# Node layers of a graph network: the vector path's two weight products joined into one

### What is the reference?

```python
S = agg[:, :2 * F] @ (W1_s / np.sqrt(2 * F))
V = jnp.einsum('nmi,mc->nci', agg[:, 2 * F:8 * F].reshape(n, 2 * F, 3), W1_v) / np.sqrt(2 * F)
S = shifted_softplus(S)
S = S @ (W2_s / np.sqrt(C))
V = jnp.einsum('nci,cd->ndi', V, W2_v) / np.sqrt(C)
return jnp.concatenate([S, V.reshape(n, 3 * C)], axis=1)
...
x = x + _L0_gnn_ref(_layernorm(x, axis=-1), ...)
x = x + _L0_ffn_ref(_layernorm(x, axis=-1)[None], L0_ffn_w_up, L0_ffn_w_down)[0]
x = x + _L1_gnn_ref(_layernorm(x, axis=-1), ...)     # begins with layernorm(x) @ weight
x = x + _L1_ffn_ref(...)
```

### Which lines change?

The product of the two scaled vector weights, `w12`, is formed once on TensorE, from `w1v` transposed and `w2v`, with two copies on ScalarE. The first layer then does the scalars only (two products of 128 columns; the two of 384 columns go), and its copy on ScalarE is 128 wide instead of 512. The second layer takes the vectors straight from `agg`, six products of 128 columns a tile in place of three, and one for the scalars as before. The vectors of the batch's first two tiles are put ahead of the wait for softplus.

```diff
@@ -1014,6 +1014,8 @@
         agg = m.sb("agg", [P, TB, 2 * D])
         w1s = m.sb("w1s", [P, 2, P])
         w1v = m.sb("w1v", [P, 2, P])
+        w1v_t = m.sb("w1v_t", [P, 2, P])
+        w12 = m.sb("w12", [P, 2, P])
         w2s = m.sb("w2s", [P, P])
         w2v = m.sb("w2v", [P, P])
         qup = m.sb("qup", [P, 4, FF], BF16)
@@ -1025,7 +1027,7 @@
         wsum = m.sb("wsum", [P, 8])
         soft = m.sb("soft", [P, TB, P])
 
-        sT = agg[:, :, 0:D].rearrange("p j (k n) -> p j k n", k=4)
+        sT = agg[:, :, 0:P]
         xn = m.sb("xn", [P, TB, D])
         xp = m.sb("xp", [P, TB, D])
 
@@ -1056,7 +1058,8 @@
         totals = m.sem("totals")
         first_ok = m.primed("first_ok")
         soft_ok = m.sem("soft_ok")
-        vT_ok = m.primed("vT_ok")
+        joined = m.sem("joined")
+        sT_taken = m.primed("sT_taken")
         sT_ok = m.primed("sT_ok")
         second_ok = m.primed("second_ok")
         x1_ok = m.primed("x1_ok")
@@ -1133,6 +1136,14 @@
             pe.wait_ge(measured, 1)
             nc.tensor.matmul(ps_1[:, 0, 0:2], onesf[:], wsum[:, 0:2], start=True, stop=True).then_inc(totals, 1)
             pe.wait_ge(scaled, 1)
+            for k in range(2):
+                mm = nc.tensor.transpose(ps_t[:, k * P:(k + 1) * P], w1v[:, k, :], ident)
+            mm.then_inc(joined, 1)
+            pe.wait_ge(scaled, 2)
+            for k in range(2):
+                mm = nc.tensor.matmul(ps_o[:, 0, k * P:(k + 1) * P], w1v_t[:, k, :], w2v[:], start=True, stop=True)
+            mm.then_inc(joined, 1)
+            pe.wait_ge(scaled, 3)
             pe.wait_ge(ternary, 1)
 
             def project(i, n):
@@ -1160,23 +1171,23 @@
 
                 t, b = i * TB + j, j % 2
                 pe.wait_ge(agg_in[j], 16 * i + 16)
-                pe.wait_ge(vT_ok, ONE + i * TB + (j - 1 if j else 0))
+                pe.wait_ge(sT_taken, ONE + i * TB + (j - 1 if j else 0))
                 for k in range(2):
-                    nc.tensor.matmul(ps_1[:, b, 0:P], w1s[:, k, :], agg[:, j, k * D:k * D + P],
-                                     start=(k == 0), stop=(k == 1), skip_group_check=True)
-                for k in range(2):
-                    mm = nc.tensor.matmul(ps_1[:, b, P:], w1v[:, k, :], agg[:, j, k * D + P:(k + 1) * D],
+                    mm = nc.tensor.matmul(ps_1[:, b, 0:P], w1s[:, k, :], agg[:, j, k * D:k * D + P],
                                           start=(k == 0), stop=(k == 1), skip_group_check=True)
                 mm.then_inc(first_ok, 1)
 
-            def back(i, j):
-
-                t = i * TB
-                pe.wait_ge(x1_ok, ONE + t + (j - 1 if j else 0))
-                for k in range(4):
-                    mm = nc.tensor.matmul(ps_2[:, j % 2, k * P:(k + 1) * P], sT[:, j, k, :],
-                                          (w2s if k == 0 else w2v)[:], start=True, stop=True)
-                mm.then_inc(second_ok, 1)
+            def back_vectors(i, j):
+
+                pe.wait_ge(x1_ok, ONE + i * TB + (j - 1 if j else 0))
+                for c in range(1, 4):
+                    for k in range(2):
+                        nc.tensor.matmul(ps_2[:, j % 2, c * P:(c + 1) * P], agg[:, j, k * D + c * P:k * D + (c + 1) * P],
+                                         w12[:, k, :], start=(k == 0), stop=(k == 1), skip_group_check=True)
+
+            def back_scalars(i, j):
+                nc.tensor.matmul(ps_2[:, j % 2, 0:P], sT[:, j, :], w2s[:], start=True, stop=True,
+                                 skip_group_check=True).then_inc(second_ok, 1)
 
             def turn_codes(i, j, parts, ready):
                 b = j % 2
@@ -1202,16 +1213,20 @@
                 mm.then_inc(down_ok, 1)
 
             def batch(i, first, last):
+                pe.wait_ge(x2_ok, ONE + i * TB)
+                for j in range(2):
+                    back_vectors(i, j)
                 pe.wait_ge(sT_ok, ONE + i + 1)
-                pe.wait_ge(x2_ok, ONE + i * TB)
                 for j in range(TB):
-                    back(i, j)
+                    if j >= 2:
+                        back_vectors(i, j)
+                    back_scalars(i, j)
                     if not first:
                         project(i - 1, j)
                 if not first:
                     for n in range(IN_BACK, IN_BACK + IN_NORM):
                         project(i - 1, n)
-                pe.wait_ge(vT_ok, ONE + (i + 1) * TB)
+                pe.wait_ge(sT_taken, ONE + (i + 1) * TB)
                 for j in range(TB):
                     turn_codes(i, j, 4, q_ok)
                     if not first:
@@ -1240,9 +1255,13 @@
         def _(act):
             act.wait_ge(w_in, 16 * 7)
             nc.scalar.mul(w1s[:], w1s[:], float(1 / np.sqrt(2 * P)))
+            nc.scalar.mul(w2s[:], w2s[:], float(1 / np.sqrt(P)))
             nc.scalar.mul(w1v[:], w1v[:], float(1 / np.sqrt(2 * P)))
-            nc.scalar.mul(w2s[:], w2s[:], float(1 / np.sqrt(P)))
             nc.scalar.mul(w2v[:], w2v[:], float(1 / np.sqrt(P))).then_inc(scaled, 1)
+            act.wait_ge(joined, 1)
+            nc.scalar.copy(w1v_t[:], ps_t[:, 0:2 * P].rearrange("p (k n) -> p k n", k=2)).then_inc(scaled, 1)
+            act.wait_ge(joined, 2)
+            nc.scalar.copy(w12[:], ps_o[:, 0, 0:2 * P].rearrange("p (k n) -> p k n", k=2)).then_inc(scaled, 1)
             act.wait_ge(ternary, 1)
             link = Link(act, link_a)
 
@@ -1263,12 +1282,12 @@
 
             def take_first(i, j):
                 act.wait_ge(first_ok, ONE + i * TB + j + 1)
-                nc.scalar.copy(sT[:, j], ps_1[:, j % 2, :].rearrange("p (k n) -> p k n", k=4)).then_inc(vT_ok, 1)
+                nc.scalar.copy(sT[:, j], ps_1[:, j % 2, 0:P]).then_inc(sT_taken, 1)
 
             def softplus(i):
                 act.wait_ge(sT_ok, ONE + i)
-                act.wait_ge(vT_ok, ONE + (i + 1) * TB)
-                link(nc.scalar.activation(soft[:], sT[:, :, 0, :], ACT.Abs))
+                act.wait_ge(sT_taken, ONE + (i + 1) * TB)
+                link(nc.scalar.activation(soft[:], sT, ACT.Abs))
                 link(nc.scalar.activation(soft[:], soft[:], ACT.Exp, scale=-1.0))
                 nc.scalar.activation(soft[:], soft[:], ACT.Ln, bias=half[:], scale=0.5).then_inc(soft_ok, 1)
 
@@ -1364,7 +1383,7 @@
                     norms.tile(dve, j, a)
 
                 dve.wait_ge(soft_ok, i + 1)
-                nc.vector.scalar_tensor_tensor(out=sT[:, :, 0, :], in0=sT[:, :, 0, :], scalar=0.0, in1=soft[:],
+                nc.vector.scalar_tensor_tensor(out=sT, in0=sT, scalar=0.0, in1=soft[:],
                                                op0=ALU.max, op1=ALU.add).then_inc(sT_ok, 1)
                 for j in range(TB):
                     add_graph(j)
```

### What does the profiler show before the change?

One profiled execution on the slowest core, in us unless ns is written; L12 is line 12 of the kernel. 1 busy time (PEld: TensorE's weight loads), 2 busy tenths in 40 slices (PEclk: granted clock), 3 DMA queues, 4 the chain that ended last, 5 costly groups with the idle time before them and its releaser, 6 DMA issues. The chain is left out here.

```text
span 5753.0 us, 104181 instructions
## 1 busy us (share of the span) xinstructions
PE 4855.7 (84%) x25138; PEld 3308.1 (58%) x25139; DVE 3880.5 (67%) x7233; ACT 2662.3 (46%) x6623; POOL 3334.1 (58%) x3663
## 2 busy tenths in 40 slices
PE   0789999979999999999999668877777777663998
PEld 0344455548888888888888544432222222363776
DVE  8987566647888888888888577755555555454554
ACT  0677777766666666666666423320000000021333
POOL 1577777767777776777776300007777777433433
PEclk7899999999999999999999888879999999855999
DMA  6555677767777777877777712217777777854776
GB/s 259 215 209 223 242 269 279 272 230 252 252 253 255 251 256 250 256 251 252 252 255 247 259 65 77 77 59 208 208 209 208 208 209 209 189 191 151 135 134 116
DMA packets 412007, 1207.12 MB, mean 210 GB/s; under 512 B 83292, under 2 KB 96816, under 8 KB 411184
## 3 DMA queue, kind: packets, MB, share of 16 engines
q0 software_dynamic: 227488, 725.83, 41.6%
q10 hardware_dynamic: 63360, 234.32, 12.9%
q1 hardware_dynamic: 121104, 246.36, 11.9%
HBM read 819.38 MB, written 386.87 MB: 210 GB/s over the span
## 5 line engine op out<-in xcount | busy, mean ns | idle before, releaser
L1469 POOL DMA_INDIRECT p_got<-table_b,p_index x880 | 837.6, 952 | 909.6 <-ACT p_index L1459 633.8
L831 POOL DMA_INDIRECT p_got<-table_a,p_words x880 | 929.2, 1056 | 570.8 <-DMA p_words<-rows 274.2
L1497 PE MATMUL p_ps_a<-p_got,p_hot 128*128 128x512 f32 x1760 | 834.2, 619 | 308.3 <-DMA p_got<-table_b,p_index 212.8
L368 POOL DMA_INDIRECT rows<-p_stage,p_index x784 | 807.7, 1030 | 411.8 <-issue 338.7
L859 PEld LDWEIGHTS p_ps_a<-p_hot,p_m 128*128 128x128 f32 x5280 | 729.2, 192 | 232.6 <-issue 0.9
L894 ACT ACTIVATE p_hot<-p_hot,p_words 128x128 f32<-128x128 f32 x2640 | 820.1, 389 | 14.4
L392 PE MATMUL p_ps_w<-p_wf,p_h 128*128 128x512 f32 x1568 | 821.5, 605 | 0.0
L944 DVE SCALAR_TENSOR_TENSOR p_sums<-p_sums,edge_keep,p_ps_a 128x1024 f32 x441 | 564.5, 1280 | 350.5 <-PE p_ps_a L862 350.5
L1497 PEld LDWEIGHTS p_ps_a<-p_got,p_hot 128*128 128x128 f32 x1760 | 326.2, 195 | 816.0 <-issue 750.1
L862 PE MATMUL p_ps_a<-p_hot,p_m 128*128 128x128 f32 x5280 | 734.6, 276 | 0.0
L859 PE MATMUL p_ps_a<-p_hot,p_m 128*128 128x128 f32 x5280 | 732.2, 275 | 0.0
(11 more groups left out here) (328 smaller groups left out, 7597.4 us busy)
## 6 DMA issues: line engine op xcount, KB each, us to landing
p_words<-rows ACTq DMA_DIRECT2D x440, 520.0 KB, 4.0
rows<-p_zeros SPq DMA_DIRECT2D x98, 520.0 KB, 2.9
p5b_rows<-moe SPq DMA_DIRECT2D x112, 256.0 KB, 3.4
agg<-p_sums SPq DMA_DIRECT2D x49, 512.0 KB, 4.4
p_agg<-agg SPq DMA_DIRECT2D x49, 512.0 KB, 4.7
p_got<-table_a,p_words POOLq DMA_INDIRECT x880
p_got<-table_b,p_index POOLq DMA_INDIRECT x880, 3.7
p_feat<-in_edges SPq DMA_DIRECT2D x98, 128.0 KB, 2.5
```

Of the source, the lines that this page charges most:

```text
L368: nc.gpsimd.indirect_dma_start(out=io["rows"], out_offset=bass.IndirectOffsetOnAxis(ap=index[:, k, c:c + 1], axis=0), in_=stage[:, k, c, : ...
L831: nc.gpsimd.indirect_dma_start(out=got[:, u, c, :], out_offset=None, in_=io["table_a"], in_offset=bass.IndirectOffsetOnAxis(ap=words[:, u, ...
L1469: nc.gpsimd.indirect_dma_start(out=got[:, k, c, :], out_offset=None, in_=io["table_b"], in_offset=bass.IndirectOffsetOnAxis(ap=index[:, k, ...
L1497: nc.tensor.matmul(ps_a[:, g, :], hot[:, u % 2, c, :], got[:, u, c, :], start=(c % 2 == 0), stop=(c % 2 == 1)).then_inc(spent, 1)
```

### What were the times without the change?

| what | before |
|---|---|
| median of 3 runs | 5758.9 us (5758.62 to 5760.22) |
| the profiled execution | 5754.8 us, span 5753.0 us |
| TensorE matmul busy, whole span | 4855.7 us (84%) |
| VectorE busy, whole span | 3880.5 us (67%) |
| ScalarE busy, whole span | 2662.3 us (46%) |
| one second layer, 3457.5 to 3474.6 us: TensorE / VectorE busy, granted clock | 15.69 / 11.83 of 17.10 us, 0.78 |
| one down phase, 3502 to 3521 us: TensorE / VectorE busy, granted clock | 15.69 / 13.00 of 19.00 us, 0.91 |
| end of that batch, 3521 to 3532 us: TensorE / VectorE busy, granted clock | 3.24 / 8.43 of 11.00 us, 0.75 |

### What did the forecast say?

VectorE was taken to set the node layers' time except where its adds wait for TensorE. 26 us won at the down product less 3 lost in the second layer, about 23 us, gave 5736 us, 8 times in 10 between 5720 and 5750.

### Did it help?

New time over old: 0.9968, so close to no change.

The median fell from 5759.1 us (5756.88 to 5760.24, 8 runs) to 5739.79 us (5736.74 to 5745.86, 8 runs): the ratio is 0.9968, interval 0.9957 to 0.9979, so 19.3 us or 0.3% faster. The profiled execution took 5739.81 us, its span 5738.0 us.

The account below looks back on a forecast made before the run.

Parts of the forecast that it names:

- Main cause: Down product: without the next batch's first-layer vector products between, VectorE waits less for TensorE; 26 us won in six batches.
- The size in the down phase: Down product: 2.6 us at the first tile, nearly all of the other 1.9; 4.4 us in each of six batches.
- That TensorE would become the bound of tiles three to seven in the second layer: Second layer: seven products with the projection take TensorE 2.40 us a tile against 1.62 on VectorE, so TensorE bounds these.
- The loss in the second layer: Second layer, seven tiles: 13.7 to about 14.4 us, 0.7 lost in six batches, about 1 won in first; 3 net.
- The low clock at the restart: Second layer: TensorE idles again after the two tiles begun ahead, so it restarts at the low clock; no separate size.
- The two tiles begun ahead: Before softplus ends: they cost nothing as TensorE idles 11 us, and take most of the second layer's first 2.44 us wait.
- The other side, that the thinner work holds the clock low through the second layer: Second layer: tiles at 4.8 us instead of 2.4, 12 us lost a batch, about 5800 us; slower was given 0.04.
- The weight product at the start: Kernel start: forming the joined weight hides under the 34 us wait for the node rows.

### Why was the prediction right, and where a step missed?

The forecast was 5736 us with a range of 5720 to 5750, from a gain of 26 us in the down phases (down product, add to the residual, and the next batch's first layer between them) and a loss of 3 us in the second layers (the piece from the softplus step to the add of the seventh tile). The time was 5739.8 us, 19.3 us under the 5759.1 us of before. On the two traces the down phases were 29.9 us shorter and the second layers 10.7 us longer: the direction and the main cause were right, both terms too small, one by 4 us and the other by 8. That the forecast came within 4 us is in part luck, as these two errors partly cancelled.

**Main cause: right.** The time fell because TensorE no longer runs two products of 384 columns between the down products, which VectorE waits for. In a middle batch VectorE's first wait for the down product fell from 3.91 to 1.33 us and the later ones went. With only these two products put back, unused, the kernel took 5765.95 us, against 5756.14 us for the kernel before on the same chip, and the node layers 518.2 us instead of 489.7. ScalarE's narrower copy of the first layer's result (0.27 us instead of 0.58) and the two tiles begun ahead were still there in that run, so neither makes this gain by itself.

**The size in the down phase: somewhat low.** I counted 4.4 us a batch, six times. It was 4.4 in the first batch, 4.9 to 5.1 in the next five and 0.4 in the last. In a middle batch the first wait gave 2.6 us as counted. The later six adds gave 2.4 us, not 1.8: I took VectorE to need 2.17 us a tile, the distance of two adds less the wait written beside the second, and it needs 2.08. The seventh add, 0.86 us late before, no longer waits.

**That TensorE would become the bound of tiles three to seven in the second layer: right, with the third tile dearer than forecast.** The forecast was 2.40 us a tile. The adds of tiles four to seven come 2.42, 2.00, 2.41 and 2.42 us after the one before, and VectorE waits 0.7 us at three of them; the third tile's comes 3.84 us after the second's.

**The loss in the second layer: the step that missed.** I had the piece 0.7 us longer in six batches and 1 us shorter in the first. It was 1.5 to 1.6 us longer in five, 3.4 us in the last and 0.3 us shorter in the first. Three things were too small or left out. The first is the third tile at the low clock: I expected the low clock at the restart, but in a middle batch the third add came 3.84 us after the second; where 20 unused products kept the clock full it came after 2.24 us. In the first batch, too, the third add waited 0.89 us, where before it waited for nothing. The second is a new wait: before, TensorE did four products of the next tile while ScalarE copied the transposed rows for the projection. With one scalar product left to do there it arrives first, and waits 0.3 us at the low clock, 0.5 us where it was kept at the full clock. The third is that I carried a middle batch over to the last. Before the change the last batch met the low clock for a shorter time (0.91 on average from 3.4 to 6.9 us after the softplus step, where a middle batch had 0.50), so it took 13.6 us instead of 15.3 and had more to lose. That accounts for 1.7 of its 3.4 us. How much of the 0.9 us that a middle batch lost beyond the forecast goes to each of the first two was not measured.

**The low clock at the restart: right, and now priced.** The granted clock was 0.50 in the first 3.5 us of the second layer, after 5.7 us in which TensorE idled. With 20 unused products in that idle time the clock was 1.00 at the restart in six of the seven batches, the second layer 2 us shorter in five, the node layers 8.0 us shorter, and the kernel at 5725.4 us, ratio 0.9947 to its before, where the change had 0.9968. The Trainium skill, in "TensorE: Matmul & The Clock Gate", Part 1, says that "the default state is throttled, and activity releases the throttle". The traces agree in the main, 0.50 after idling and 1.00 after the unused products, though in one batch the clock fell again 1 to 2 us after the restart.

**The two tiles begun ahead: right that they are free, too lightly treated.** The idle time that I counted on, 11 us, was a mean that includes the first batch's 20.3 us; in the others it was 9.5 to 9.7 us, still more than enough. With the weights joined and no tile ahead of softplus the kernel took 5760.27 us (ratio 1.0006 to before, no measurable difference): the second layer's first add waited 3.56 us and its second 1.70, and the second layers lost 30.1 us where the down phases won 26.4. The two tiles ahead alone, with nothing joined, gave 5748.3 us (ratio 0.9986, 7.8 us). So the join pays only together with them: put ahead of softplus in the joined kernel they are worth 22.9 us of the node layers, in the kernel before 9.2.

**The other side, that the thinner work holds the clock low through the second layer: did not happen.** In a middle batch the granted clock was 1.00 from 7 us after the softplus step on, and the full speed came sooner after the restart than before the change.

**The weight product at the start: hidden, as forecast.** VectorE waited 34.3 us for the rows of `x` after the change and 34.2 before.

### What carries over to other kernels?

Joining two weights by algebra moves work as well as removing it: price it stage by stage, since the stage that loses work and the one that gains it can be bound by different engines. Here the join alone won 26 us where VectorE waited for TensorE and lost 30 where TensorE then became the bound; with two tiles begun ahead of softplus it won 30 and lost 11. Work that doesn't depend on a long step of another engine belongs ahead of the wait for it. And when TensorE idles ahead of a critical chain, filling the idle time, even with unused products, can pay: here it gave 8 us more, though not where the idle time was far longer than the filling.

### What was not expected of the hardware?

The same code met the low clock for different times in different batches of one execution. Before the change, the middle batches had a granted clock of 0.50 for the whole of the first 6.9 us from the softplus step; the last batch had not (columns: stretch, its length, the busy time of TensorE, its weight loads, VectorE, ScalarE and GpSimd, the granted clock, share and rate of the DMA engines):

```profile
3757.90:3761.30 3.40, 2.27 (x10) 2.28 (x11) 1.12 (x2) 0.00 (x0) 0.00 (x0) 0.50 0.03 5
3761.30:3764.80 3.50, 3.50 (x23) 2.91 (x22) 3.11 (x6) 0.58 (x1) 0.00 (x0) 0.91 0.00 0
```

With 20 unused products on TensorE ahead of the softplus step, one middle batch still fell to the low clock, and its second layer took 16.5 us where its neighbours' took 14.9:

```profile
3448.80:3452.20 3.40, 1.73 (x9) 1.46 (x10) 2.56 (x4) 0.59 (x1) 0.00 (x0) 0.89 0.22 31
3452.20:3455.70 3.50, 3.50 (x16) 2.54 (x15) 1.57 (x4) 0.00 (x0) 0.00 (x0) 0.62 0.67 269
```

TensorE's brief waits after the restart (1.78 of 3.45 us busy in the batch that kept the full clock) were there in both; why one fell and the others did not stays open. With two tiles begun ahead of softplus and nothing joined, the second layer took 13.2 us in three batches and 14.2 to 14.3 in three others, by turns. So a price of the clock taken from one batch is uncertain by 1 to 2 us.
